# A graph network on one core: a convolution one step later, another order of the last stages, and the states' low halves on GpSimd

**Profile.** How to read it: one execution, slowest core, us unless ns; L and a number is a source line. 1 busy time by engine, 2 the same in 40 slices (tenths; PEclk the granted TensorE clock), 3 DMA queues, 4 the chain that set the end, 5 groups by cost and what they waited for, 6 DMA issues and landing times.

```text
span 516.8 us, 7332 instructions
## 1 busy us (share of the span) xinstructions
PE 496.4 (96%) x2393; PEld 242.3 (47%) x2393; DVE 420.5 (81%) x799; ACT 300.9 (58%) x551; POOL 223.8 (43%) x208
## 2 busy tenths in 40 slices
PE   7899999999999999999999999699999999999985
PEld 5344444444444444444555443245454444564554
DVE  3788988899978899998778999946778988757885
ACT  4546556645555566666667655455566556755564
POOL 3533552534553466633545344524212534212464
PEclk9999999999999999999999999989999999999997
DMA  8676253655527456446725655422234242322212
GB/s 278 207 164 168 43 161 85 157 152 105 123 42 183 107 98 163 104 84 157 157 81 126 167 123 140 62 51 51 41 72 91 47 92 56 60 61 46 64 41 82
DMA packets 131611, 55.46 MB, mean 107 GB/s; under 512 B 95140, under 2 KB 123252, under 8 KB 131572
## 3 DMA queue, kind: packets, MB, share of 16 engines
q1 hardware_dynamic: 106336, 31.93, 30.6%
q10 hardware_dynamic: 25236, 23.05, 14.7%
HBM read 27.70 MB, written 4.19 MB: 62 GB/s over the span
## 4 chain that ended last, share of the span: by engine, by line
PE 73%; DVE 17%; ACT 5%; issue 3%; DMA 1%; POOL 1%; ACTq 0%; POOLq 0%; DVEq 0%
PE pA L652 21%; PE pR L659 5%; PE pR L657 5%; PE pR L658 5%; PE pZ L658 5%; PE pZ L657 5%; PE pZ L659 5%; PE pHN L657 3%; DVE T L1140 3%; PE pHN L658 3%; PE pHN L659 3%; PE pIN L657 3%; PE pIN L659 3%; PE pIN L658 3%; DVE H L1153 2%
## 5 line engine op out<-in xcount | busy, mean ns | idle before, releaser
L469 POOL TENSOR_TENSOR ZH<-Z,H 128x512 f32<-128x512 f32 x80 | 102.8, 1284 | 233.9 <-ACT Z L959 230.0
L652 PE MATMUL pA<-A,NAT 128*128 128x512 fp8e4 x640 | 152.9, 382 | 1.4 <-DVE A L1129 1.4
L963 ACT ACTIVATE pIN<-T,COLS 128x512 f32<-128x512 f32 x80 | 55.4, 692 | 85.1 <-DVE T L1144 85.1
L652 PEld LDWEIGHTS pA<-A,NAT 128*128 128x128 f16 x640 | 62.9, 99 | 74.6 <-issue 3.7
L946 ACT ACTIVATE HT<-H 128x512 f16<-128x512 f32 x74 | 46.7, 631 | 63.0 <-DVE H L1153 63.0
L1140 DVE SCALAR_TENSOR_TENSOR T<-pHN,BHN,R 128x512 f32<-128x512 f32 x80 | 59.7, 747 | 22.2 <-ACT R L952 22.2
L1149 DVE SCALAR_TENSOR_TENSOR pIN<-Z,pIN 128x512 f32<-128x512 f32 x80 | 55.1, 689 | 19.7 <-ACT pIN L963 19.4
L952 ACT ACTIVATE R<-pR,BRZ 128x512 f32<-128x512 f32 x80 | 54.5, 681 | 23.3 <-PE pR L659 23.3
L1158 DVE TENSOR_TENSOR HT<-H,HT 128x512 f16<-128x512 f32 x74 | 52.7, 713 | 18.7 <-ACT HT L946 13.3
L1135 DVE TENSOR_TENSOR AG<-pA,AG 128x512 f16<-128x512 f32 x80 | 54.7, 684 | 12.6 <-ACT AG L942 12.5
L942 ACT ACTIVATE AG<-pA 128x512 f16<-128x512 f32 x80 | 47.2, 589 | 24.4 <-PE pA L652 21.7
(11 more groups left out here) (213 smaller groups left out, 837.3 us busy)
## 6 DMA issues: line engine op xcount, KB each, us to landing
AS<-in_adj_dram ACTq DMA_DIRECT2D x13, 1024.0 KB, 6.0
XR<-in_x_dram ACTq DMA_DIRECT2D x16, 256.0 KB, 2.9
XS<-in_x_dram ACTq DMA_DIRECT2D x13, 256.0 KB, 3.2
out_dram<-Y SPq DMA_DIRECT2D x16, 192.0 KB, 2.2
AS<-in_adj_dram SPq DMA_DIRECT2D x2, 1024.0 KB, 9.7
AS<-in_adj_dram SPq DMA_DIRECT2D x4, 256.0 KB, 5.0
NAT<-HT SPq DMA_TRANSPOSE x64, 3.1
XS<-in_x_dram SPq DMA_DIRECT2D x3, 256.0 KB, 7.8
```

Source lines behind the costliest of these rows:

```text
L469: g_.tensor_tensor(ZH[:, :], Z[:, :], H[:, b, :], ALU.mult).then_inc(zh_p, 1)
L652: last = mm(pA2[:, k % 2, :], NAT[:, k % 2, h, i, :], A8[:, b, i, :], start=(h == 0 and i == 0), stop=(h == 1 and i == NI - 1))
L963: fn(pIN[:, :], T[:, :], ACT.Tanh, bias=BI[:, 2:3], scale=UNSCALE).then_inc(n_a, 1)
```

**Starting point.**

| | before |
|---|---|
| median of 3 runs | 517.53 us (517.07 to 518.02) |
| the profiled execution | 518.59 us, span 516.8 us |
| PE busy | 496.4 us (96%) |
| DVE busy | 420.5 us (81%) |
| ACT busy | 300.9 us (58%) |
| POOL busy | 223.8 us (43%) |
| mean granted clock | 0.988 |

**Reference program.**

```python
# L0: five layers on 16 graphs of 512 nodes x 128, one gated unit for all
A = (adj != 0)
h = x
for l in range(5):
    m = einsum('bnd,de->bne', h, weight[l])
    agg = einsum('bij,bid->bjd', A, m)
    gi, gh = agg @ w_ih.T + b_ih, h @ w_hh.T + b_hh
    r, z = sigmoid(i_r + h_r), sigmoid(i_z + h_z)
    n = tanh(i_n + r * h_n)
    h = (1 - z) * n + z * h
x = layernorm(x + h * nodemask[..., None])
# L1: five groups of the first 25 nodes, two graph convolutions each
for g, idx in enumerate(GROUPS):
    h = relu(norm_adj_g @ (x_g @ W1[g]) + b1[g])
    out_g = relu(norm_adj_g @ (h @ W2[g]) + b2[g])
    fused[:, idx] += softmax(fusion_w)[g] * out_g
out = layernorm(x + fused)
```

**Patch.**

1. In `CONV_AT` five stages of the second chunk's convolution come one step later (54 to 58 become 55 to 59); its last two stay.
2. `state_lo`, the low half of each new state, goes from VectorE's program to GpSimd's, ahead of the kept share of the next step.
3. The first merged weights are formed in bank `pIN` and not in half of `pA2`, and TensorE waits for `wh_lo` after them; the wait for `wc_lo` ahead of the second aggregation goes.
4. In the last stages: the convolution's second half goes by groups 0 to 2 and 3 to 4, not 0 and 1 to 4, in other banks; biases are laid in the banks earlier; the last graph's transposes come after the first part's products; the masks of the last two graphs change engines, as do parts of two normalisations.

```diff
 CONV_AT = [[(40, 0), (41, 0), (42, 0), (43, 0), (44, 0), (45, 0), (46, 1)],
-           [(54, 0), (55, 0), (56, 0), (57, 0), (58, 0), (60, 0), (61, 1)],
+           [(55, 0), (56, 0), (57, 0), (58, 0), (59, 0), (60, 0), (61, 1)],
...
-        LAST_BANKS = [pA2[:, 1, :], pC, pA2[:, 0, :], pA2[:, 1, :], pC, pA2[:, 0, :], pC]
+        LAST_BANKS = [pA2[:, 1, :], pC, pA2[:, 0, :], pC, pA2[:, 1, :], pR, pZ]
+        LAST_PARTS = [slice(0, 3), slice(3, G)]
# SyncE
+                if b == E0:
+                    sp.wait_ge(f_dn, 1)
                 if b == B - 1:
-                    sp.wait_ge(f_dn, 1)
+                    sp.wait_ge(f_dv, 1)
# GpSimd
+            def state_lo(k):
+                b = GRAPH[k]
+                pool.wait_ge(h_hi, KEPT[k])
+                g_.tensor_tensor(HT[:, b, 1, :], H[:, b, :], HT[:, b, 0, :], ALU.subtract).then_inc(h_lo, 1)
...
             natural_lo(2)
+            state_lo(0)
             kept_share(1)
...
+                if SPLIT[k - 1]:
+                    state_lo(k - 1)
                 kept_share(k)
...
             residual(B - 2)
+            normalise(E0, range(2))
             residual(B - 1)
             inverse_root(B - 2)
             inverse_root(B - 1)
-            normalise(B - 1, range(2))
             inverse_root_z(TAIL)
# TensorE
             pe.wait_ge(wi_v, 1)
+            merge(0, pIN)
             pe.wait_ge(wh_lo, 1)
-            merge(0, pA2[:, 1, :])
             gates_of_state(0, first_messages)
             pe.wait_ge(x_lo, 1)
             transpose_x(1, pF)
             gates_of_messages(0)
-            pe.wait_ge(wc_lo, 1)
             aggregate(1)
...
             conv_b(1, LAST_BANKS[2])
+            pe.wait_ge(sig_r, K)
+            biases(LAST_PARTS[0], LAST_BANKS[5][:, 0:3 * D])
+            pe.wait_ge(sig_z, K)
+            biases(LAST_PARTS[1], LAST_BANKS[6][:, 0:2 * D])
             pe.wait_ge(c_ea, 5 * TAIL + 3)
+            conv_s(range(0, 3), LAST_BANKS[3])
             back(B - 1)
-            conv_s([0], LAST_BANKS[4])
-            conv_s(range(1, G), LAST_BANKS[3])
-            biases(slice(1, G), LAST_BANKS[5][:, :])
+            conv_s(range(3, G), LAST_BANKS[4])
             pe.wait_ge(c_ea, 5 * TAIL + 4)
-            biases(slice(0, 1), LAST_BANKS[6][:, 0:D])
-            conv_d(TAIL, [0], LAST_BANKS[6], True)
+            conv_d(TAIL, range(0, 3), LAST_BANKS[5], True)
             pe.wait_ge(c_ea, 5 * TAIL + 5)
-            conv_d(TAIL, range(1, G), LAST_BANKS[5], True)
+            conv_d(TAIL, range(3, G), LAST_BANKS[6], True)
# ScalarE
                     read_a(TAIL, LAST_BANKS[0])
-                    read_b(TAIL, 0, LAST_BANKS[1])
                 reset_gate(k)
                 update_gate(k)
...
-                if k >= EARLY - 1:
+                if EARLY - 1 <= k <= EARLY:
                     masked(E0 + k - EARLY + 1)
+                if k == EARLY + 1:
+                    read_b(TAIL, 0, LAST_BANKS[1])
                 new_gate(k)
...
             read_b(TAIL, 1, LAST_BANKS[2])
-            act.wait_ge(c_mm, STAGES * TAIL + 4)
-            fn(S2[:, 0, :], LAST_BANKS[4][:, 0:D], ACT.Copy).then_inc(c_ea, 1)
-            normalise(B - 4)
-            act.wait_ge(c_mm, STAGES * TAIL + 5)
-            fn(S2[:, 1:G, :].rearrange("p g e -> p (g e)"), LAST_BANKS[3][:, :], ACT.Copy).then_inc(c_ea, 1)
+            normalise(E0, range(2, NI))
+            masked(B - 1)
+            for part, groups in enumerate(LAST_PARTS):
+                act.wait_ge(c_mm, STAGES * TAIL + 4 + part)
+                n = (groups.stop - groups.start) * D
+                fn(S2[:, groups, :].rearrange("p g e -> p (g e)"), LAST_BANKS[3 + part][:, 0:n],
+                   ACT.Copy).then_inc(c_ea, 1)
# VectorE
-                if SPLIT[k - 1]:
-                    state_lo(k - 1)
...
                 if k == EARLY:
                     early_stats()
+                    dve.wait_ge(f_mv, E0)
+                    stats_of_rows(E0)
                     early_x()
                 if k == EARLY + 1:
-                    variances(E0)
                     stats(E0 + 1)
...
                 if k == EARLY:
-                    dve.wait_ge(f_mv, E0)
-                    stats_of_rows(E0)
+                    variances(E0)
                 prepare(k)
+            masked(B - 2)
             new_state(K - 1)
-            dve.wait_ge(f_mv, B - 2)
-            stats_of_rows(B - 2)
-            masked(B - 1)
-            variances(B - 2)
             scales(B - 4)
             scales(B - 3)
+            stats(B - 2)
+            fused(TAIL, range(0, 3))
             stats(B - 1)
             scales(B - 2)
+            fused(TAIL, range(3, G))
+            stats_z(TAIL)
             scales(B - 1)
-            fused(TAIL, [0])
-            fused(TAIL, range(1, G))
-            stats_z(TAIL)
+            normalise(B - 1, range(2))
             normalise_z(TAIL)
```

More of the change, by code:

```diff
@@ L311, in graph_net_kernel @@
         f_dn = sem("f_dn")
+        f_dv = sem("f_dv")
         c_mm = sem("c_mm")
@@ L1035, in _ @@
             fn(WT, pIN[:, :], ACT.Copy).then_inc(wi_v, 1)
-            merged_hi(0, pA2[:, 1, :])
+            merged_hi(0, pIN)
             natural_hi(1)
@@ L1153, in new_state @@
                 v.tensor_tensor(H[:, GRAPH[k], :], ZH[:, :], pIN[:, :], ALU.subtract).then_inc(h_v, 1)
[L1155 to L1158, removed]
             def early_lo():
@@ L1239, in scales, with normalise @@
                                 ALU.subtract, ALU.mult).then_inc(f_nb, 1)
+            def normalise(b, blocks):
+                w = b % 4
+                for i in blocks:
+                    last = v.tensor_scalar(Y[:, w, i, :], Y[:, w, i, :], MV[:, w, i, 0:1], RS[:, w, i:i + 1],
+                                           ALU.subtract, ALU.mult)
+                last.then_inc(f_dv, 1)
             def softmax_shift():
@@ L1313, in fused @@
                     else:
-                        dve.wait_ge(c_mm, STAGES * TAIL + (7 if g else 6))
-                        src = LAST_BANKS[5][:, (g - 1) * D:g * D] if g else LAST_BANKS[6][:, 0:D]
+                        part = int(g >= 3)
+                        dve.wait_ge(c_mm, STAGES * TAIL + 6 + part)
+                        src = LAST_BANKS[5 + part][:, (g - 3 * part) * D:(g - 3 * part + 1) * D]
                     if g != first:
@@ L1348, in _ @@
             cast_first(1)
-            merged_lo(0, pA2[:, 1, :])
+            merged_lo(0, pIN)
             cast_first(2)
```

**Forecast.** The prediction took TensorE, busy 96% of the span, to set the time in mid-kernel. Its terms summed as 517.5 - 6.6 - 1.2 + 0.5 = 510.2 us, with a range of 508.5 to 513.0.

**Effect.** New time over old: 0.9866, so faster.

The changed kernel takes 511.70 us (median of 6 runs, 511.19 to 511.83), beside 518.06 us for the kernel before (6 runs, 517.07 to 520.29). The ratio is 0.9866, with a 95% interval of 0.9842 to 0.9890: 1.3% less time. The profiled execution took 511.83 us, with a span of 510.0 us.

The account below looks back on a forecast made before the run.

Parts of the forecast that it names:

- The wait and the clock behind it: Mid-kernel, second chunk's first convolution matmul: the 4.08 us wait for X goes and 2.5 us of half clock return, minus 6.6 us.
- The low halves on GpSimd: Across the steps: 94 us more on GpSimd, 53 us off VectorE; taken as zero, some tenths either way.
- The transposes by DMA: State transposes in the steps: they have more than a step of slack, so no cost was counted.
- The start: First steps: TensorE's 1.26 us wait for the third graph's casts goes; with the other bank, about 1.2 us faster.
- The end: Last stages: biases fill part of a 2.15 us wait, but the last graph's transposes come 1 to 2 us later; 0.5 slower.
- The rival: GpSimd hands the kept share over late, 0.15 us a step over 80 steps, 12 us, time 522 us; chance of slower 0.06.

**Why the prediction was right, and which of its terms were not.**

The main cause of the 6.4 us (518.06 to 511.70) is that the second chunk's first convolution matmul was asked for one step before its input X existed. With those five stages moved alone the kernel took 513.05 us beside 518.54, some 5.5 us of it.

- **The wait and the clock behind it, forecast at 6.6 us: right in mechanism and nearly in sum.** TensorE waited 4.08 us, and then ran at a granted clock of 0.50, the lower of its two levels (1.2 of 2.4 GHz). With matmuls of no use laid in that wait, which itself stayed, the clock stayed 1.00 and 2.76 us came back; the forecast had 2.5. So the pair was worth 4.08 + 2.76 = 6.84 us. With the convolution's stages moved alone, 5.70 of it came by the starts of the steps, near 6.84 less the new wait of 1.18; with everything changed it was 6.73 over the same steps.
- **The new wait, which the forecast did not have: 1.18 us.** VectorE had two scale operations, 1.11 and 1.16 us long, ahead of the new state. The old wait hid them; without it, TensorE waited for the state in the same step. With the two behind the state that wait was gone, but 0.77 us came up one step on, behind ScalarE's normalisation of 1.65 us, which starts when X is there, and only 0.44 us were left as gain. The forecast asked whether X would be in time, and did not ask what else TensorE needed in the step that it now reached 4 us sooner.
- **The low halves on GpSimd, forecast at zero apart from the start: mis-sized, about 1 us faster.** With all changes but this one the kernel took 512.95 us, 1.25 more than with it. Of this, 0.32 us lie in the first three steps, which the forecast counted under the start, and 1.04 us in the steps from 50 to 53. There VectorE was busy 18.41 of 18.93 us before, and 16.90 of 17.89 with the change. With the low halves alone on GpSimd TensorE gained 1.03 us in the same steps. The forecast looked for a cost on GpSimd and credited VectorE's relief with time only at the start. That this gain and the new wait of 1.18 us nearly cancel is luck: it is why the forecast of 6.6 us for mid-kernel came out so near 6.73.
- **The transposes by DMA, forecast to have more than a step of slack: not everywhere.** In the kernel after TensorE waited once, near the end of the steps, 0.28 us for a transpose of a state. The other three kernels with the low halves on GpSimd have that wait too, 0.19 to 0.21 us, and one of them a second of 0.48 us; the kernels that have the low halves on VectorE have none.
- **The start, forecast at 1.2 us faster: this step failed, it gave 0.32.** The wait of 1.26 us for the third graph's cast did go, but 0.29 us for a transpose by DMA came in its place, so that 0.94 us were won at first. But the fourth graph's first half cast stands ahead of the next new state on VectorE. It now ran beside a GpSimd operation and took 1.60 us for 0.68, the state came late, and TensorE waited 0.84 us for it, where it had waited 0.23: 0.62 us went again. With this cast behind the state TensorE gained 1.24 us from step 1 to step 3, the size that was forecast. All of the 0.32 came with the low halves: with them alone on GpSimd the first three steps took 24.26 us, as in the kernel after, and with everything but them 24.57, as before. The other bank for the first merged weights showed no gain: the first gate matmul of step 0 began at 7.86 to 8.69 us in the traces with it, and at 7.93 to 8.60 without.
- **The end, forecast at 0.5 us slower: no difference that the traces can tell.** From the start of the last step to the end of the span the kernel before took 21.79 us and the kernel after 21.98; but the four traces with the old end range from 21.70 to 22.15, and the four with the new from 21.97 to 22.02. The biases filled part of the wait, and the products behind it ran at full clock, 12 and 8 of them in 1.60 and 1.06 us, where 16 had taken 3.32 at a granted clock of 0.56. So TensorE was done about 2 us sooner after the start of the last step, while the last graph's transposes came 0.9 us later, near the 1 to 2 us of the forecast. Whether the one paid for the other is not shown: in both kernels the last 9 us of the chain that ended last hold no work of TensorE.
- **The start's bank and the new end together.** With the start's bank and the end changed beside the convolution, and the low halves left on VectorE, the kernel took 512.95 us against 513.05 for the convolution alone: no difference that can be told.
- **The rival, GpSimd's kept share 0.15 us late in each step and 522 us:** it did not come. GpSimd's busy time rose from 223.8 to 311.1 us of 510, and VectorE waited 1.0 us in all for the kept share.

Summed: forecast 6.6 + 1.2 - 0.5 = 7.3 us less, and 6.8 in the spans of the traces. The start gave 0.9 less than forecast, mid-kernel 0.1 more, and the end cost 0.3 less; all other stretches together lost 0.1. By the medians it is 6.4 us, as the profiled execution of the kernel before was 0.5 us over its median. That the low halves' effect is one of VectorE's room rests on the steps where it appears and on the runs with and without it; no run varied VectorE's load by itself. This row shows VectorE's load (third pair, 18.41 us) in the kernel before, from step 50 to 53:

```profile
307.92:326.85 18.93, 17.69 (x79) 7.21 (x78) 18.41 (x35) 9.49 (x16) 9.51 (x8) 1.00 0.56 108
```

The next rows show the products at the end: two of the kernel before, by the timeline and by the stretch with its clock, and two of the kernel after.

```profile
504.90 3.32 PE L768 MATMUL pA<-W2S,H 128*128 128x128 f32 x16
```

```profile
504.90:508.20 3.30, 3.30 (x18) 3.30 (x18) 3.19 (x20) 1.85 (x5) 2.44 (x2) 0.56 0.01 2
```

```profile
496.28 1.60 PE L780 MATMUL pC<-W2S,H 128*128 128x128 f32 x12 [0.49 <-ACT H L1014]
...
498.15 1.06 PE L780 MATMUL pA<-W2S,H 128*128 128x128 f32 x8
```

**What to carry to other kernels.**

A wait of some us on TensorE costs more than its length, as the matmuls behind it can run at half clock: price both, and if the wait can't be moved, laying matmuls of no use in it brings back the second part. When a wait is taken out of one step, list all that the engine needs in that step, and look at what stands in the producers' programs ahead of each, since the next latest takes over. When work moves to GpSimd, its cost need not appear on GpSimd: look for VectorE's operations on SBUF that now start beside it. Here the variances took 621 ns each for 225.

**What the runs showed of the hardware.**

Several kinds of VectorE's operations that work on SBUF alone are held up when they start while a GpSimd operation runs: in these traces the casts, the scales NB and X, and the variances VE of 128x4. The short ones end just behind the GpSimd operation. In the kernel after X, 0.34 us long in the kernel before, took 1.16 us and ended at 334.28, with GpSimd's operation ending at 334.20; NB, 147 ns at its shortest, took 1.11 us and ended at 333.11, GpSimd's at 333.09.

```profile
331.49 1.60 POOL L463 TENSOR_TENSOR H<-HT 128x512 f32<-128x512 f16 x1
...
332.00 1.11 DVE L1242 SCALAR_TENSOR_TENSOR NB<-MV,RS 128x4 f32<-128x4 f32 x1
...
333.05 1.15 POOL L453 TENSOR_TENSOR NAT<-XS,NAT 128x512 f16<-128x512 f32 x1
333.12 1.16 DVE L1247 TENSOR_SCALAR X<-Y,MV,RS 32x128 f32<-32x128 f32 x1
```

A cast of 128x1024, 0.68 us alone, took 1.17 us on average in the 15 cases of 30 where it started during a GpSimd operation of 128x512, and ended 0.55 to 0.61 us behind it. It goes the other way too: where the cast had begun first it kept its 0.68 us, and the kept share took 1.71 us for 1.27.

```profile
324.06 0.68 DVE L1144 TENSOR_SCALAR A<-AS 128x1024 fp8e4<-128x1024 f32 x1
324.15 1.71 POOL L473 TENSOR_TENSOR ZH<-Z,H 128x512 f32<-128x512 f32 x1
```

Not every operation on SBUF is held: the statistics ST took 0.28 us each, whether they started during such a GpSimd operation (27 of 64) or not. VectorE's operations with an operand in PSUM, such as the new state's, kept their 0.69 us. The Trainium skill (GPSIMD Engine Reference, Key points) says that GpSimd shares its SBUF interfaces with VectorE, with contention for VectorE's instructions in a 2-port mode or with two SBUF inputs. The trace agrees for NB, which reads two tensors in SBUF and was held, and for ST, which reads one and was not. No row here shows in which mode X, VE and the casts ran.

How long the low clock lasts behind the same wait differs from one execution to the next: the aggregation behind it took 3.62 us in one trace and 2.77 in another, behind waits of 4.08 and 4.09 us. Of 11 runs of the kernel before, the three with a mean granted clock over 0.990 took 517.0 to 517.7 us, the seven at 0.988 took 518.2 to 518.9, and the one at 0.990 took 519.2. The profiled execution is of the second kind, so the 2.8 us that the low clock cost may be those of the longer case.
